# Graph layer kernel: edges of the expert gate grouped by sets of destination tiles, and all four experts inside the edge loop

## The chip, the cores and the metric

The kernel runs on one core of one Trainium2 chip, as a single launch. The metric is device microseconds of the whole kernel; before the change the median of three runs is 9803.3 us (9803.19 to 9812.32).

## The reference, cut to what matters

The kernel computes two layers on 6250 nodes of 256 channels (graph attention, a hyperbolic mixer, mixtures of experts, edge attention over 200,000 edges, and more). The change touches one part of the first layer: a mixture of four experts whose gate is itself a graph attention over 131,072 edges between 8192 rows. The kernel holds 6250 rows, padded to 49 tiles of 128, and clamps or ignores what lies beyond them. Cut to the essentials:

```python
h = (x_flat @ W_gat).reshape(M, HEADS, NUM_EXPERTS)          # 4 heads x 4 experts
a_src = (h * att_src).sum(-1); a_dst = (h * att_dst).sum(-1)
e = leaky_relu(a_src[src] + a_dst[dst], 0.2)
ee = exp(e - e_max[dst]); denom = segment_sum(ee, dst)
msg = h[src] * (ee / denom[dst])[:, :, None]
agg = segment_sum(msg, dst) + b_gat
scores = layernorm(agg, ln_gamma, ln_beta).reshape(M, HEADS, NUM_EXPERTS).mean(1)
w = softmax(top_k(scores, 2))
for ei in range(4):
    g = where(topk_i == ei, w, 0).sum(-1)
    out += g[..., None] * (gelu(x @ W1[ei] + b1[ei]) @ W2[ei] + b2[ei])
```

`src` and `dst` are random; nothing orders the 131,072 edges by `dst` on the way in. The four experts' outputs do not depend on the gate; only the weights with which they are added do.

## The kernel before, in words

The program is a row of blocks, each written by hand for the five engines with semaphores between them; a barrier of all engines stands between two blocks. So a block lasts as long as its slowest engine. The order is: load x; `layernorm_phase` (ln0); `gather_phase` (a first block that makes a table and a second that gathers rows from it with GpSimd's indirect DMAs); `mixer_phase` (a first block of statistics, a second that does the work, on seven groups of seven tiles); `norm_phase` (ln1); `gate_phase`; `experts_phase` as "moe0"; then layer 1, which the change does not touch.

`gate_phase` has four parts.

- The first block (gate1) projects all rows to 16 values and two logits per head, writes the 80-byte source rows (`stable`, 20 floats a node) to DRAM and takes each edge's destination apart by shifts and comparisons.
- The edge loop (gate2) takes the edges as they come, in 128 groups of 8 steps of 128 edges. For each group GpSimd gathers 8 times 128 source rows (L1144). SyncE sends a row of destination numbers to all partitions; VectorE compares it with the lane number (`rpick`, L1214); TensorE looks up the destination logits with 48 products of 100 columns (`psel`, L1310); VectorE picks one of 25 tiles (`tile_hot`, `prod`, `ad`) and makes the weights' logits, ScalarE the exponentials. VectorE then makes a one-hot row of 1050 numbers for each step (`pick`, L1239) and spreads the messages, split in three bf16 parts, over six blocks of 20 columns (`wide`, L1256). TensorE adds the group into PSUM with 8 x 3 x 3 = 72 products of 350 columns (`sums`, L1320): each edge is multiplied against all 1050 destinations of one of six blocks. TensorE's program adds a group as soon as `wide` of that same group is there.
- In the first 49 pairs of groups the loop also carries one tile of experts 0 and 1: `hidden` (L1292), Gelu on ScalarE (L1165), `down` (L1301), a copy on ScalarE (`y`, L1170) and a store to DRAM (`early`).
- gate4 and gate3 turn the sums back and make the weights (`gates`).

`experts_phase` "moe0" computes experts 2 and 3 over all rows, reads the stored outputs of experts 0 and 1 back and adds all four to `k.X`.

GpSimd computes the addresses of its own DMAs: an indirect DMA moves 128 rows, one for each partition's index. In ln0, in the first block of `gather_phase`, in `mixer_phase`, ln1 and gate1 GpSimd has nothing or a few fills to do.

## Time and profile before

| what | us |
|---|---|
| median of three runs | 9803.3 |
| the profiled execution: its own time | 9795.94 |
| its span | 9794.3 |
| PE busy, share | 7896.6 (81%) |
| DVE busy, share | 6610.0 (67%) |
| POOL busy, share | 3186.8 (33%) |
| ACT busy, share | 2384.0 (24%) |

The page's strip of 40 slices (245 us each) shows the stages as plateaus: PE at nine tenths with POOL at five in the seventh to fourteenth slice is the edge loop, and the same pair of plateaus later is layer 1's edge stage. The shares of the table are averages over stages with different limits, so the change has to be read stage by stage: a view by windows, cut at the barriers between blocks, gives each stage's length and what each engine did in it.

### The profile page before, as it was taken

To read this page: it belongs to the slowest core of one execution; us is meant where nothing else is said; L and a number is where in the kernel's file an instruction comes from. 1 tells how busy PE (TensorE), PEld (TensorE's weight loads), DVE (VectorE), ACT (ScalarE), POOL (GpSimd) and SP (SyncE) were. 2 spreads that over 40 slices of the span, in tenths; PEclk is the share of its full clock that TensorE was granted. 3 is DMA by queue.
4 is the path that set the end of the run, shared out by engine and by line. 5 is a ranking of instruction groups with operands and counts; after the bars stand their busy time and mean duration, and the time that the engine had idled before them with its cause. 6 is when DMAs were issued, how large, how long until landed. Compare 5 with 4: busy or idle time off the path is not lost. (4 is left out here: it accounts for less than half of the span.)

```text
span 9794.3 us, 159719 instructions
## 1 busy us (share of the span) xinstructions
PE 7896.6 (81%) x45913; PEld 5519.3 (56%) x45913; DVE 6610.0 (67%) x11200; ACT 2384.0 (24%) x5038; POOL 3186.8 (33%) x2986
## 2 busy tenths in 40 slices
PE   4288759999999979677875788888888888778595
PEld 3144448888888856325653455555555555556363
DVE  5346657777777953797764788888888888733222
ACT  3024311111111012113431233333333333222121
POOL 0400025555555620000000455555555555400202
PEclk7699869999999989899997899999999999999797
DMA  1100011111111120000003555555555555600222
GB/s 52 35 3 0 0 28 27 27 27 27 29 29 27 24 45 31 33 0 1 0 8 128 155 168 167 166 166 167 166 168 165 167 166 167 160 36 0 98 75 78
DMA packets 520339, 738.64 MB, mean 75 GB/s; under 512 B 170261, under 2 KB 374023, under 8 KB 518715
## 3 DMA queue, kind: packets, MB, share of 16 engines
q0 software_dynamic: 177856, 476.11, 17.9%
q1 hardware_dynamic: 342395, 261.45, 9.0%
q8 instruction: 45, 0.74, 0.0%
q14 instruction: 43, 0.35, 0.0%
HBM read 656.66 MB, written 81.72 MB: 75 GB/s over the span
## 5 line engine op out<-in xcount | busy, mean ns | idle before, releaser
L2451 POOL DMA_INDIRECT kept_XT<-ktable,edge_coli x1248 | 1307.5, 1048 | 1046.6 <-PE edge_pacc L2575 706.9
L1320 PE MATMUL gate_sums<-gate_pick,gate_wide 128*120 128x350 bf16 x9216 | 1407.5, 312 | 115.8 <-DVE gate_wide L1256 115.8
L1144 POOL DMA_INDIRECT gate_gs<-gate_stable,gate_idx x1024 | 1161.4, 1134 | 957.6 <-DVE gate_idx L1208 667.0
L1320 PEld LDWEIGHTS gate_sums<-gate_pick,gate_wide 128*120 128x120 bf16 x9216 | 1215.7, 133 | 284.7 <-issue 131.0
L2542 PE MATMUL edge_pq<-kept_X,edge_MT 128*128 x3312 | 964.3, 424 | 66.5 <-issue 33.1
L2575 PE MATMUL edge_pacc<-kept_XT,edge_M 128*128 128x264 f32 x2448 | 916.8, 461 | 0.0
L2652 ACT ACTIVATE sums_acc<-edge_pacc x1632 | 638.5, 391 | 1131.0 <-PE edge_pacc L2575 1105.8
L2542 PEld LDWEIGHTS edge_pq<-kept_X,edge_MT 128*128 128x128 f32 x3312 | 513.0, 192 | 486.2 <-issue 476.2
L2574 PE MATMUL edge_pacc<-edge_zb 128*128 128x264 bf16 x1632 | 486.7, 298 | 191.2 <-DVE kept_XT L2771 181.7
L2451 POOL DMA_INDIRECT edge_rest<-ktable,edge_coli x416 | 446.8, 1074 | 309.4 <-PE edge_pacc L2575 194.6
L2574 PEld LDWEIGHTS edge_pacc<-edge_zb 128*128 128x128 bf16 x1632 | 161.9, 99 | 647.8 <-issue 641.5
L2708 DVE TENSOR_TENSOR kept_XT<-kept_XT,edge_pep 128x1024 f32<-128x1024 f32 x312 | 381.1, 1221 | 192.0 <-PE edge_pep L2522 172.1
L2715 DVE TENSOR_TENSOR kept_XT<-kept_XT,edge_pq 128x512 f32<-128x512 f32 x622 | 412.9, 685 | 144.0 <-PE edge_pq L2542 119.5
L2624 ACT ACTIVATE edge_MT<-edge_pmt 128x512 f32<-128x512 f32 x414 | 247.3, 597 | 882.0 <-PE edge_pmt L2529 880.2
L2575 PEld LDWEIGHTS edge_pacc<-kept_XT,edge_M 128*128 128x128 f32 x2448 | 409.8, 209 | 44.4 <-issue 14.0
L1239 DVE TENSOR_SCALAR gate_pick<-gate_iota_lo,gate_lo 128x1050 bf16<-128x1050 f16 x1024 | 425.2, 491 | 0.8
L1256 DVE TENSOR_TENSOR gate_wide<-gate_hot,gate_m 128x960 bf16<-128x960 f32 x384 | 421.9, 1154 | 4.4
L2722 DVE TENSOR_REDUCE edge_S<-kept_XT 128x32 f32<-128x1024 f32 x311 | 379.5, 1220 | 16.1
L2771 DVE TENSOR_TENSOR kept_XT<-kept_XT 128x1024 f32<-128x1024 f32 x306 | 355.6, 1218 | 0.0
L2529 PE MATMUL edge_pmt<-kept_ident,edge_M 128*128 128x128 f32 x1656 | 262.5, 281 | 102.3 <-ACTq L2630 78.5
L1170 ACT ACTIVATE gate_y<-gate_ey 128x512 f32<-128x512 f32 x49 | 29.4, 599 | 1123.1 <-PE gate_ey L1301 1123.1
L1732 PE MATMUL kv_pS<-kv_feat,kv_v 128*33 128x512 f32 x784 | 202.5, 609 | 120.2 <-DVE kv_feat L1644 120.2
(575 smaller groups left out, 13815.0 us busy)
## 6 DMA issues: line engine op xcount, KB each, us to landing
edge_attr<-in_edge_attr SPq DMA_DIRECT2D x1664, 32.0 KB
gate_row<-gate_rows SPq DMA_DIRECT2D x130, 256.0 KB
edge_mask<-step_mask SPq DMA_DIRECT2D x824, 28.2 KB
kept_XT<-ktable,edge_coli POOLq DMA_INDIRECT x1248
gate_gs<-gate_stable,gate_idx POOLq DMA_INDIRECT x1024
kept_XT<-in_L_ffn_w SPq DMA_DIRECT2D x16, 1024.0 KB, 9.4
early_experts<-gate_y SPq DMA_DIRECT2D x49, 256.0 KB, 2.2
moe_ey<-early_experts SPq DMA_DIRECT2D x14, 896.0 KB, 6.7
```

What stands on the lines that cost most here:

```text
L1144: nc.gpsimd.indirect_dma_start(gs[:, g[1] % 2, u, :], None, stable, bass.IndirectOffsetOnAxis(ap=idx[:, g[1] % 2, u:u + 1], axis=0)).then_ ...
L1239: last = nc.vector.tensor_scalar(pick[:, g[1] % 2, u, :], iota_lo[:], steps(lo, g, 1, u), None, ALU.is_equal)
L1256: last = nc.vector.tensor_tensor(wide[:, b, r].rearrange("p u (h c) -> p u h c", c=MW), hot[:].unsqueeze(3).to_broadcast((P, U0, RH, MW)), ...
L1320: last = nc.tensor.matmul(sums[0:RW, c, 0:RB], wide[:, g[1] % 2, r, u, :], pick[:, g[1] % 2, u, c * RB:(c + 1) * RB], start=False, stop=False)
L2451: nc.gpsimd.indirect_dma_start(kv(g, h)[:, n % HG, H1:], None, ktable, bass.IndirectOffsetOnAxis(ap=coli[:, g[1] % 2, n:n + 1], axis=0)).t ...
L2542: last = nc.tensor.matmul(pq[:, m, j % 2 * D:(j % 2 + 1) * D], MT[:, q % 2, j, :], qf[:, bass.ds(r[0], D)], start=True, stop=True)
L2574: nc.tensor.matmul(pacc[:, bass.ds(r[1], VP)], zb[:, 0:P], zb[:], start=True, stop=False, skip_group_check=True)
L2575: nc.tensor.matmul(pacc[:, bass.ds(r[0], VP)], M[:, g[1] % 2, n, :], kv(g, h)[:, j, 0:VP], start=False, stop=False, skip_group_check=True) ...
L2652: nc.scalar.activation(accf[:, bass.ds(r[3], VP)], pacc[:, bass.ds(r[2], VP)], ACT.Copy).then_inc(flushed.sem, 1)
L2708: nc.vector.tensor_tensor(k4, k4, ep.unsqueeze(2).to_broadcast((P, 4, H1, D1)), ALU.add).then_inc(biased.sem, 1)
L2715: nc.vector.tensor_tensor(k2, k2, pq[:, m].rearrange("p (j c) -> p j c", c=D), ALU.mult).then_inc(q_used.sem, 1)
L2722: chain(nc.vector.tensor_reduce(S[:, b, :, 4 * q:4 * q + 4].rearrange("p h j -> p j h"), key_rows(g, q).rearrange("p j (h c) -> p j h c", ...
```

## The change

1. A new block, `places_phase`, runs right after x is loaded. It gives each edge a place in an order by window: destination tile t belongs to window t mod 9, so a window holds 6 tiles at most; edges with a destination beyond the kernel's rows go along with a mark that selects nothing. VectorE marks each window's members, a running sum (scan) for each of nine windows numbers them, and TensorE adds up the partitions' counts. Each window begins at a multiple of 512 places, which gives 132 groups of 1024 places instead of 128.
2. 1024 indirect DMAs of GpSimd, `send`, each write 128 rows of 12 bytes (source, row within the tile, which of six tiles) to their places. They are dealt out over the existing blocks: 96 in ln0, 64 in the first block of `gather_phase`, 64 and 512 in the mixer's two blocks, 32 in ln1, and the last 256 in gate1, which then reads the ordered list back, turns it with 48 transposes, copies it with ScalarE, and writes the rows that the loop broadcasts.
3. In the loop a step of 128 edges now meets one window. The lookup is 24 products of 24 columns, the sums are 24 products of 128 columns whose place in PSUM comes from a register loaded from `windows`. `pick` is one operation over 8 x 128 elements instead of eight over 1050; `prod` and its reduction cover 6 tiles instead of 25; ScalarE makes a widened copy of the one-hot row in bf16 (`hotx`) and `wide` multiplies two bf16 operands.
4. Every group of the first 98 carries two experts of a tile, so all four are done in the loop: `hidden` of this group, `down` of the group before, then the lookup of the next group and the sums of the group before. VectorE adds the bias (`y`) in place of ScalarE's copy.
5. `experts_phase` "moe0" is gone; `combine_phase` reads four stored outputs per tile (25.7 MB in all, twice what was read before) and adds them with the weights. `gather_phase` reads `k.XT` in place, without ScalarE's copy.

TensorE's program inside the loop before (a pair of groups, with a tile): `eh` and `ey` are the experts' first and second product, `psel` the lookup, `sums` the sums.

```order
L1292 MATMUL gate_eh<-kept_XT,gate_w 128x128
L1292 MATMUL gate_eh<-kept_XT,gate_w 128x128 x7
L1292 MATMUL gate_eh<-kept_XT,gate_w 128x128 [waits gate2_gelus]
L1310 MATMUL gate_psel<-gate_T,gate_rpick 128x100 [waits gate2_sel_used]
L1310 MATMUL gate_psel<-gate_T,gate_rpick 128x100 x47
L1320 MATMUL gate_sums<-gate_pick,gate_wide 120x350 [waits gate2_widened,gate2_picked]
L1320 MATMUL gate_sums<-gate_pick,gate_wide 120x350 x71
```

The same place after, one group of the pair (the second is the same with the other two experts):

```order
L1476 MATMUL gate_eh<-kept_XT,gate_w 128x128 [waits gate2_gelus]
L1476 MATMUL gate_eh<-kept_XT,gate_w 128x128 x7
L1485 MATMUL gate_ey<-gate_w,gate_hid 128x256 [waits gate2_y_ready]
L1485 MATMUL gate_ey<-gate_w,gate_hid 128x256 x7
L1494 MATMUL gate_psel<-gate_T,gate_rpick 128x24
L1494 MATMUL gate_psel<-gate_T,gate_rpick 128x24 x10
L1504 MATMUL gate_sums<-gate_pick,gate_wide 120x128 x12
```

The 72 wide products became two times 12, `ey` moved from the end of every second group into every group ahead of the lookup, and the sums are those of the group before.

VectorE in the loop before, from the logits to the end of a group:

```order
L1234 TENSOR_TENSOR gate_msg<-gate_msg,gate_ad 128x8x4 [waits gate_order]
L1239 TENSOR_SCALAR gate_pick<-gate_iota_lo,gate_lo 128x1050
L1241 TENSOR_TENSOR gate_hot<-gate_iota_hi,gate_hi 128x48
L1247 TENSOR_TENSOR gate_msg<-gate_gs,gate_msg 128x8x16 [waits gate2_exps,gate_order]
L1208 COPY gate_idx<-gate_si 128x8
L1256 TENSOR_TENSOR gate_wide<-gate_hot,gate_m 128x960 [waits gate_order]
```

and after (`y` is there only with a tile):

```order
L1416 TENSOR_TENSOR gate_msg<-gate_msg,gate_ad 128x8x4 [waits gate_order]
L1420 TENSOR_TENSOR gate_pick<-gate_along,gate_lo 128x1024
L1427 TENSOR_TENSOR gate_y<-gate_ey,gate_b 128x512 [waits gate2_y_stored,gate2_y_done]
L1432 TENSOR_TENSOR gate_msg<-gate_gs,gate_msg 128x8x16 [waits gate2_exps]
L1392 COPY gate_idx<-gate_si 128x8
L1442 TENSOR_TENSOR gate_wide<-gate_hotx,gate_m 128x960 [waits gate2_spread_out,gate_order]
```

Eight operations over 1050 elements became one over 1024, and `idx`, which releases GpSimd's gathers two groups ahead, stands behind `y`.

GpSimd in the mixer's second block after; before, the block held the three fill rows alone:

```order
L878 MEMSET mix_blk 128x128
L881 MEMSET mix_blk 32x32 [waits mix_made]
L881 MEMSET mix_blk 32x32 x3
L239 DMA gate_slots<-places_chunk 135168x3 [waits places_fetched1]
L239 DMA gate_slots<-places_chunk 135168x3 x7
L226 DMA places_chunk<-gate_moves 128x128 [waits places_sent0]
L239 DMA gate_slots<-places_chunk 135168x3 x24
```

The last four rows stand there sixteen times: 512 sends, and a load of the next list for every 32.

The diff, cut to its core:

```diff
+def send(nc, pool, places, n):
...
+    for c in range(first, first + n // CHUNK):
+        pool.wait_ge(places.fetched[c % 3], 16 * (c // 3 + 1))
+        for u in range(CHUNK):
...
+            nc.gpsimd.indirect_dma_start(places.slots, bass.IndirectOffsetOnAxis(ap=places.chunk[:, c % 3, u, 3:4].bitcast(I32), axis=0),
+                                         places.chunk[:, c % 3, u, 0:3], None, bounds_check=SL - 1, oob_is_err=False).then_inc(places.sent[c % 3], 16)
+def places_phase(nc, k, a, places):
...
+                for j in range(NW):
+                    chain(nc.vector.tensor_tensor_scan(run[:, j % 2], one[:], member[:, j], 0.0, ALU.mult, ALU.add))
+                    chain(nc.vector.copy_predicated(place[:], member[:, j, 1:].bitcast(I32), run[:, j % 2, 1:]))
...
 def gate_phase
+            @block.gpsimd
+                def _(pool):
+                    send(nc, pool, places, S0 - places.done)
...
+                        nc.scalar.activation(hotx[:], hot[:].unsqueeze(3).to_broadcast((P, U0, RH, MW)), ACT.Copy).then_inc(spread_out.sem, 1)
...
-                        for u in range(U0):
-                            last = nc.vector.tensor_scalar(pick[:, g[1] % 2, u, :], iota_lo[:], steps(lo, g, 1, u), None, ALU.is_equal)
+                        nc.vector.tensor_tensor(pick[:, g[1] % 2], along[:].unsqueeze(1).to_broadcast((P, U0, P)),
+                                                steps(lo, g).unsqueeze(2).to_broadcast((P, U0, P)), ALU.is_equal).then_inc(picked.sem, 1)
...
-                                for c in range(3):
-                                    last = nc.tensor.matmul(sums[0:RW, c, 0:RB], wide[:, g[1] % 2, r, u, :], pick[:, g[1] % 2, u, c * RB:(c + 1) * RB],
+                                last = nc.tensor.matmul(sums[0:RW, bass.ds(r[u // 4], P)], wide[:, g[1] % 2, r3, u, :], pick[:, g[1] % 2, u, :],
...
-                experts_phase(nc, k, "moe0", w1[2:], b1[2:], w2[2:], b2[2:], E0 - 2, lambda e, t: gates[:, bass.ds(t, 1), e + 2], k.X,
+def combine_phase(nc, k, early, gates, dst):
...
+                for i in range(NG):
+                    dve.wait_ge(fetched[i % 2], (i // 2 + 1) * 16 * E0)
+                    for e in range(E0):
+                        for t in range(GT):
+                            last = nc.vector.scalar_tensor_tensor(x, y[:, i % 2, e, t, :], gates[:, i * GT + t, e:e + 1], x, ALU.mult, ALU.add)
```

## Rows read from the trace of the kernel before

**Rows 1.** Windows by stage: start:end, length, busy by engine (count), PE clock, DMA share, GB/s

```profile
23.00:166.00 143.00, 45.06 (x196) 39.84 (x196) 69.72 (x308) 72.73 (x161) 0.00 (x0) 0.74 0.00 0
166.00:257.00 91.00, 53.65 (x196) 43.73 (x196) 68.84 (x35) 11.77 (x7) 0.00 (x0) 0.77 0.27 79
...
567.00:1241.00 674.00, 518.01 (x1456) 288.55 (x1456) 402.52 (x288) 278.94 (x370) 0.68 (x5) 0.92 0.00 1
...
1284.00:1384.00 100.00, 44.01 (x199) 42.91 (x199) 23.32 (x43) 13.52 (x9) 0.04 (x1) 0.52 0.16 24
1384.00:3539.00 2155.00, 2027.40 (x17766) 1830.13 (x17766) 1671.12 (x3716) 290.89 (x667) 1162.95 (x1028) 0.99 0.13 28
...
3587.00:3963.00 376.00, 345.49 (x1232) 236.91 (x1232) 135.68 (x217) 80.02 (x119) 0.00 (x0) 0.97 0.13 41
```

**Rows 2.** The edge loop in two windows: with expert tiles, then without them

```profile
1395.00:3111.00 1716.00, 1633.22 (x14209) 1478.81 (x14208) 1291.65 (x2872) 284.24 (x638) 904.60 (x797) 1.00 0.13 28
3111.00:3537.00 426.00, 393.00 (x3555) 350.83 (x3555) 378.40 (x842) 6.65 (x29) 250.37 (x222) 0.99 0.12 23
```

**Rows 3.** Costliest groups of the page, section 5, for the edge loop

```profile
L1320 PE MATMUL gate_sums<-gate_pick,gate_wide 128*120 128x350 bf16 x9216 | 1407.5, 312 | 115.8 <-DVE gate_wide L1256 115.8
L1144 POOL DMA_INDIRECT gate_gs<-gate_stable,gate_idx x1024 | 1161.4, 1134 | 957.6 <-DVE gate_idx L1208 667.0
...
L1239 DVE TENSOR_SCALAR gate_pick<-gate_iota_lo,gate_lo 128x1050 bf16<-128x1050 f16 x1024 | 425.2, 491 | 0.8
```

**Rows 4.** Timeline of one group without a tile: start, length, engine, line, [idle before]

```profile
3408.47 3.29 DVE L1256 TENSOR_TENSOR gate_wide<-gate_hot,gate_m 128x960 bf16<-128x960 f32 x3
...
3408.65 2.28 PE L1310 MATMUL gate_psel<-gate_T,gate_rpick 128*128 128x100 bf16 x48
...
3410.76 1.83 POOL L1144 DMA_INDIRECT gate_gs<-gate_stable,gate_idx  x1 [0.31 <-issue]
...
3411.91 10.95 PE L1320 MATMUL gate_sums<-gate_pick,gate_wide 128*120 128x350 bf16 x72 [0.98 <-DVE gate_wide L1256]
```

**Rows 5.** Timeline of a group with a tile

```profile
2027.48 3.61 PE L1301 MATMUL gate_ey<-gate_w,gate_hid 128*128 128x256 f32 x16
...
2030.93 3.73 PE L1292 MATMUL gate_eh<-kept_XT,gate_w 128*128 x32
```

**Rows 6.** Timeline of the gathers of layer 0's graph attention beside VectorE

```profile
278.97 2.02 DVE L592 TENSOR_TENSOR g_prod<-g_row,g_al 128x1792 f32<-128x1792 f32 x1
279.87 1.95 POOL L567 DMA_INDIRECT g_left<-g_left_logits,g_iall  x1 [0.31 <-issue]
281.14 3.19 DVE L596 TENSOR_REDUCE g_mix<-g_prod 128x448 f32<-128x1792 f32 x1
282.13 0.96 POOL L566 DMA_INDIRECT g_row<-g_table,g_iall  x1 [0.30 <-issue]
```

**Rows 7.** Source view of the scatter by an index at L3051 (ns min/median/max)

```profile
L3051 POOL DMA_INDIRECT slots_in<-last_B,top_slot x49: 982/982/1039, 9135.9 to 9197.7; - x49
```

**Rows 8.** Timeline of VectorE over 1024 elements a partition, in the gate's first block

```profile
1361.97 0.69 DVE L1053 TENSOR_SCALAR gate_hi<-gate_lo 128x1024 bf16<-128x1024 f32 x1
1362.70 5.00 DVE L1055 SCALAR_TENSOR_TENSOR gate_hi<-gate_lo,gate_hi 128x1024 bf16<-128x1024 f32 x4
```

**Rows 9.** VectorE by line and form: a scan and a predicated copy

```profile
L3198 DVE COPY_PREDICATED kept_XT<-ex_mask,ex_const 128x1024 f32<-128x1024 int32 x16 | 20.9, 1304 | 0.5
...
L3026 DVE TENSOR_TENSOR_SCAN route_T<-route_one,route_pc 128x49 f32<-128x49 f32 x8 | 1.3, 236 | 0.0
```

**Rows 10.** VectorE by line and form in the mixer's second block

```profile
L895 DVE RECIPROCAL kept_XT<-kept_XT 128x896 f32<-128x896 f32 x14 | 80.5, 5753 | 0.5
...
L899 DVE TENSOR_TENSOR kept_XT<-kept_XT 128x896 f32<-128x896 f32 x28 | 30.6, 1092 | 1.0
```

**Rows 11.** DMA issues of the first 40 us: KB and us to landing

```profile
kept_X<-in_x SPq DMA_DIRECT2D x1, 6272.0 KB, 20.9
```

**Rows 12.** Timeline at the end of the experts' stage

```profile
3959.45 2.86 DVE L1556 SCALAR_TENSOR_TENSOR kept_X<-moe_y,L_gates,kept_X 128x256 f32 x7
```

More of the change, by code:

```diff
@@ L54 @@
 U0 = 8
-RL = 1050
 RH = 6
-TH = 25
-assert RL * RH >= N and 256 * TH >= N and 3 * 512 >= RL
+NW = 9
+RL = NW * P
+assert RL * RH >= NP
+BE = U0 // 2 * P
+SG = 132
+assert SG % 2 == 0 and SG * 2 >= (E0_EDGES + NW * (BE - 1)) // BE
+SL = SG * U0 * P
+CHUNK = 32
 E_EDGES = 200000
@@ L200, in _, with __init__ @@
                                               base=N - 1, pattern=[[-P, NT]], channel_multiplier=-1))
-def layernorm_phase(nc, k, name, src, keep=None, scale=None, shift=None, ball=None):
+class Places:
+    def __init__(self, nc, k, es):
+        s = Scope(nc, es, "places")
+        self.slots, self.moves, self.windows = k.dram("gate_slots", (SL, 3)), k.dram("gate_moves", (P, S0, 4)), k.dram("place_windows", (1, SG + 2, 4), I32)
+        self.chunk = s.sb("chunk", [P, 3, CHUNK, 4])
+        self.fetched = [s.pool_dma_sem(f"fetched{b}") for b in range(3)]
+        self.sent = [s.pool_dma_sem(f"sent{b}") for b in range(3)]
+        self.done = 0
@@ L324, in _ @@
                             last.then_inc(transposed.sem, 1)
+            if places is not None:
+                @block.gpsimd
+                def _(pool):
+                    send(nc, pool, places, 96)
             if keep is not None:
@@ L441, in _ @@
                         last.then_inc(transposed, 1)
+            if places is not None:
+                @block.gpsimd
+                def _(pool):
+                    send(nc, pool, places, 32)
             if keep is not None:
@@ L472, in groups @@
         def groups(eng, group):
-            with eng.Fori(0, NG // 2) as n:
-                group(n, 0, n * 2)
-                group(n, 1, n * 2 + 1)
-            group(NG // 2, 0, NG - 1)
-        assert NG % 2 == 1
+            for g in range(NG):
+                group(g // 2, g % 2, g)
         with nc.Block() as block:
@@ L499, in _ @@
                 stored[1].wait(sp, NG // 2)
-            @block.scalar
-            def _(act):
-                for x in copied:
-                    x.open(act)
-                def group(n, b, g):
-                    projected[b].wait(act, n)
-                    nc.scalar.activation(xs[:, b], k.XT[:, :, bass.ds(g * GC, GC)], ACT.Copy).then_inc(copied[b].sem, 1)
-                groups(act, group)
+            @block.gpsimd
+            def _(pool):
+                send(nc, pool, places, 64)
             @block.tensor
@@ L1131, in steps, with windows_of @@
                 return x[:, at:at + n] if g[0] is None else x[:, bass.ds(at, n)]
+            def windows_of(g):
+                at = group(g)
+                row = windows[:, at:at + 1, :] if g[0] is None else windows[:, bass.ds(at, 1), :]
+                tops = ((NW - 1) * P,) * 2 + ((NW - 1) * RH * GH,) * 2
+                return load_row(nc, mybir.EngineType.PE, row.rearrange("p o r -> p (o r)"), tops)
             with nc.Block() as block:
@@ L1200, in _ @@
                 def _(dve):
-                    for x in (indexed, turned, sel_used, logits, picked, widened):
+                    for x in (indexed, turned, sel_used, logits, picked, widened, spotted, y_ready):
                         x.open(dve)
                     dve.wait_ge(made, 4)
+                    dve.wait_ge(weights, 64 * E0)
                     chain = Chain(dve, order)
@@ L1266, in body @@
                         weights_of(g)
-                        places(g)
+                        lanes(g)
+                        if end:
+                            results(after(g, -1))
                         messages(g)
@@ L1436, in _, with experts_phase @@
                     nc.scalar.activation(t4[:, 3], t4[:, 3], ACT.Exp).then_inc(asteps, 1)
[L1439 removed]
+def combine_phase(nc, k, early, gates, dst):
+    with ExitStack() as es:
+        s = Scope(nc, es, "combine")
+        y = s.sb("y", [P, 2, E0, GT, D])
+        fetched = [s.sem(f"fetched{b}") for b in range(2)]
+        used, order = s.sem("used"), s.sem("order")
+        with nc.Block() as block:
+            @block.sync
+            def _(sp):
+                for i in range(NG):
+                    if i >= 2:
+                        sp.wait_ge(used, i - 1)
+                    for e in range(E0):
+                        sp.dma_start(y[:, i % 2, e], early[e, i * GC:(i + 1) * GC, :].rearrange("(t p) d -> p t d", p=P)).then_inc(fetched[i % 2], 16)
+            @block.vector
+            def _(dve):
+                chain = Chain(dve, order)
+                for i in range(NG):
+                    dve.wait_ge(fetched[i % 2], (i // 2 + 1) * 16 * E0)
+                    for e in range(E0):
+                        for t in range(GT):
+                            x = dst[:, i * GT + t, :]
+                            last = nc.vector.scalar_tensor_tensor(x, y[:, i % 2, e, t, :], gates[:, i * GT + t, e:e + 1], x, ALU.mult, ALU.add)
+                        chain(last)
+                    dve.sem_inc(used, 1)
+def experts_phase(nc, k, name, w1d, b1d, w2d, b2d, parts, gate, dst, too=None):
     FC = F0 // P
```

483 lines of the change are left out of this document (295 added, 188 removed).

## The prediction

> **What bounds the kernel now.** I read the strip of the page first: two plateaus with TensorE at nine tenths. Then I cut the run at its barriers [rows 1]. A block lasts as long as its slowest engine, so the total is a sum of lengths, and each part of the change is charged to one block. The edge loop is the longest of the blocks touched, 2155 us; the experts' stage behind it takes 376, gate1 100, the mixer's second block 674. In the loop TensorE is busy 2027 of 2155 us, at a granted clock of 0.99, its upper level of 2.4 GHz.
>
> The loop alone, in two windows [rows 2]: 98 groups with tiles in 1716 us are 17.5 us each, 30 without in 426 are 14.2 each. The costliest rows [rows 3] say what fills them: 9216 products of 350 columns, 72 a group, one run of 72 taking 10.95 us, and the lookup's 48 taking 2.28 [rows 4]. GpSimd's gathers cost 1.134 us each with 0.3 of issue between two, 8 x 1.43 = 11.5 us a group, and it then waits for the next indices (667 us in all). So TensorE bounds the loop, VectorE is right behind (378 of 426 us, 12.6 a group), and GpSimd is third at 11.5.
>
> **What sets a GpSimd DMA's price.** This decides the forecast, since the change adds 1024 of them and leaves the loop's in place. Next to a VectorE operation with two SBUF inputs a gather that began at 279.87 lasts 1.95 us; next to a reduction, with one input, one lasts 0.96 [rows 6]. In the loop the gather beside `wide`, again with two inputs, takes 1.83 [rows 4]. So a gather waits while such an operation runs: about 1 us lost per 2.02 us of operation in rows 6, 0.9 per 3.29 in rows 4, say four tenths. Undisturbed a gather takes 0.96 + 0.30 = 1.26 us; a scatter by an index, the nearest row to a `send`, started 49 times between 9135.9 and 9197.7, 61.8 / 48 = 1.287 us each, 0.982 of it busy [rows 7].
>
> The Trainium skill says this of the port pair of the two engines (SBUF — State Buffer, section "SBUF: two separate sides"): it is an exclusive lock, held for the whole instruction, and a VectorE operation takes it in a two-port mode, or with two SBUF inputs against a GpSimd operation that reads SBUF. The rows agree for two inputs. That rule reaches further in one place, which is the second rival below.
>
> **The change, block by block.**
>
> *The new block* is all added, nothing lies beside it. On 1024 elements a simple VectorE operation takes 0.69 us and one with two tensors 1.25 [rows 8]. It has some 10 simple ones (7 us), 6 of two tensors (7.5), 9 memberships (6), then nine pairs of a scan and a predicated copy. The copy is 1.30; a scan over 49 elements is 0.236 [rows 9], so 1024 lie between 1.25 (rows 8's price) and 0.236 x 1024 / 49 = 4.9; I take 2.5, since a short operation is mostly fixed cost. Pairs: 9 x 3.8 = 34. Loading 1 MB takes 5 us and writing 2 MB of moves 9, at about the 300 KB/us of x's load (6272 KB in 20.9 us [rows 11]); counts, ScalarE's last sum and barriers 13. Sum 82 us; with the scan's bounds 70 to 105.
>
> *The sends.* ln0 lasts 143 us and gets 96 sends and 3 to 5 list loads, which I price as sends: 100 x 1.287 = 129, hidden. The block at 166 lasts 91 and gets 66 x 1.287 = 85, hidden; so are 64 in the mixer's first block, and 32 in ln1 just fit. The removed copies of ScalarE were no bound there: nothing. The mixer's second block gets 528 x 1.287 = 680 us against 674 [rows 1], and there VectorE works. Each of its 14 halves has ten operations of two inputs at 1.09 us [rows 10], 153 us, and the additions to x some 38 more; 0.4 x 190 = 76 us of stall. So 680 + 76 = 756: +82 us. Bounds: +6 with no stall, +196 if all 190 are lost.
>
> gate1 gets 256 sends and 6 loads: 262 x 1.287 = 337 us, VectorE nearly idle (23 us busy). Then, one after the other: the last landing and 1.6 MB read (10 us), 48 transposes at the 3.73 / 16 = 0.23 us of an fp32 product of 128 columns [rows 5] (11), copies and the store of rows (7). 365 against 100: +265 us. This cover is missing altogether; 768 sends are nearly hidden and 256 are not.
>
> *The loop.* TensorE per group with a tile: 3.73 + 3.61 for two experts [rows 5], 24 lookups at 2.28 / 48, 1.1 us, 24 sums, between that price (1.1) and that of the old ones (10.95 / 72, 3.7); they have 128 columns for 350, so 1.4. 9.9 us. VectorE: 12.6, minus eight `pick` (8 x 0.49 = 3.9), plus one of 1.25, minus half of `rpick` and three quarters of `prod` and its reduction (2.4 by my count), plus `y` 0.7: 8.3. ScalarE's additions lie behind neither. What is left is GpSimd, whose 8 gathers are unchanged: 10.1 us if undisturbed, 11.5 as now. `wide` still has two SBUF inputs, and `pick` now has two as well (1.25 us of them), where it had one. I take 11.4. TensorE's waits go; GpSimd's are late next.
>
> Does GpSimd get its indices in time? `idx` of two groups ahead stands behind landing (2 us), logits (1.1), `pick` 1.25, `y` 0.7 and a few short ones: some 6 us after a group's last gather, while GpSimd issues the next group for 11. Yes. 132 x 11.4 = 1505, and 23 around it (13 now, 10 for twice the weights): 1528 against 2155, -627 us. Bounds: 10.1 gives 1356, 13 gives 1739.
>
> `wide` now has 16-bit operands on both sides. By the Trainium skill (VectorE: DVE Perf Modes, "What auto-detection actually checks") a two-source operation on 16-bit tensors with step one yields two results a cycle. No row of before shows one. By that rule VectorE holds the port less and a group costs about 11.1, 40 us less in all; rows 4 alone leave it at 11.4.
>
> *The last stage.* 376 us go. In its place: 25.7 MB at 300 KB/us are 12 us for each of seven groups, and 196 additions at 2.86 / 7 = 0.41 us [rows 12] 11.5. Load and additions overlap: 8 x 12 + 5 = 101 us, -275.
>
> **Sum.** 82 + 82 + 265 - 627 - 275 = -473 us. The profiled execution took 9795.94 us with a span of 9794.3, so 9323 us; it is 7 us under the median of the runs shown, which gives 9330.
>
> **Rivals.**
>
> 1. *The loop closes on TensorE or ScalarE.* `hidden` of the next group waits for this group's Gelus, these stand behind the exponential, that behind the gathers; from there Gelus and table loads take about 4 us and TensorE's 9.9 nearly fill the rest. For it: TensorE at 95% in rows 2 has the same fp32 products. Against it: by my count 0.9 us are free. At 13 us in 98 groups: +157, 9490 us.
> 2. *Reciprocals block the sends too.* The skill's rule names the two-port modes, which a one-source operation on fp32 in SBUF could be in. Here: 28 reciprocals of 5.7 us and 14 half as long in the mixer's second block [rows 10], 200 us in which no address is written, some 150 net: 9480 us. Against it: the one-input reduction of rows 6 let a gather pass.
> 3. *GpSimd undisturbed.* 10.1 us a group and no stall in the mixer: -172 - 76, 9080 us; half of it, 9205. Against it: rows 4.
> 4. *Slower.* Sends dearer than the scatter of rows 7: 12-byte pieces over 1.6 MB, or a queue that fills. The blocks hide only what fits, so past 1.287 each 0.1 us costs 26 us in gate1, 53 in the mixer and up to 20 elsewhere. 473 us are eaten at about 1.8 us a send; at 2.5, 10,040 us. For it: 1.83 and 1.95 exist. Against it: those lasted as long as one neighbour, and rows 7 is a scatter of the same 128 rows.
>
> **Chances.** Forecast (9230 to 9430) 58%; rival 1 15%; rival 2 8%; rival 3 13%; rival 4 4%; the rest 2%. Its own range aside, the 8-in-10 range goes from half of rival 3, 9190, to rivals 1 and 2, 9530. A measurement of this kernel tells 0.2% (20 us) from nothing: faster 0.95, within it 0.01, slower 0.04.
>
> **What would show each step.** The new block 70 to 105 us long; sends 0.98 us busy where VectorE is idle, more in the mixer's second block, and that block 730 to 780 us long with its end at GpSimd; gate1 about 365 with TensorE and VectorE waiting for the sends. In the loop no gather waits for `idx`, GpSimd's period is 11.4 us with and without a tile, `wide` at 1.1 or at 0.6 us; the combining stage near 100 us. Wrong I would be where groups with a tile are clearly longer than those without (rival 1), reciprocals stand beside sends of over 3 us (rival 2), or sends in gate1 last over 1.1 us (rival 4).

## The result, and the profile after

The changed kernel takes 9245.2 us (median of four runs, 9236.45 to 9263.67) against 9803.24 us: a ratio of 0.9433, 95% interval 0.9419 to 0.9447, or 558 us less. The forecast was 9330 us in a range of 9190 to 9530. The profiled execution took 9236.45 us with a span of 9234.8.

| what | before | after |
|---|---|---|
| PE busy, share | 7896.6 (81%) | 6596.3 (71%) |
| DVE busy, share | 6610.0 (67%) | 5932.0 (64%) |
| POOL busy, share | 3186.8 (33%) | 4202.9 (46%) |
| ACT busy, share | 2384.0 (24%) | 2645.8 (29%) |

The stages of the changed kernel, in a view by windows cut at its barriers (columns as in [rows 1]: start:end, length, busy time of PE, PEld, DVE, ACT and POOL, granted clock, DMA share, GB/s):

```profile
22.40:98.10 75.70, 1.00 (x4) 0.93 (x4) 59.20 (x63) 11.61 (x20) 2.87 (x6) 1.00 0.16 63
98.10:244.00 145.90, 45.42 (x196) 39.89 (x196) 72.53 (x308) 72.83 (x161) 96.81 (x101) 0.65 0.03 3
...
645.00:1374.00 729.00, 519.09 (x1456) 289.14 (x1456) 403.33 (x289) 279.45 (x371) 562.90 (x533) 0.89 0.03 4
1374.00:1419.80 45.80, 19.67 (x98) 17.30 (x98) 37.21 (x153) 15.49 (x23) 31.78 (x34) 0.65 0.03 3
1419.80:1772.10 352.30, 49.83 (x247) 48.54 (x247) 14.54 (x32) 18.80 (x21) 253.45 (x263) 0.50 0.08 9
1772.10:3263.50 1491.40, 1069.89 (x11070) 984.81 (x11070) 990.67 (x2609) 627.38 (x1245) 1120.32 (x1060) 0.88 0.27 51
...
3313.10:3413.50 100.40, 0.00 (x0) 0.00 (x0) 80.65 (x198) 0.61 (x1) 0.00 (x0) 0.50 0.80 256
3413.50:9234.80 5821.30, 4702.49 (x24425) 2951.63 (x24425) 4062.22 (x6211) 1610.73 (x3668) 1896.63 (x1844) 0.93 0.38 110
```

Read against [rows 1], the account by block is:

| block | before | after | difference | forecast |
|---|---|---|---|---|
| places | none | 75.7 | +76 | +82 |
| ln0 | 143 | 145.9 | +3 | 0 |
| gather's first block | 91 | 91 (244 to 335) | 0 | 0 |
| mixer, second block | 674 | 729 | +55 | +82 |
| ln1 | 43 | 45.8 | +3 | 0 |
| gate1 | 100 | 352.3 | +252 | +265 |
| edge loop | 2155 | 1491.4 | -664 | -627 |
| experts' stage, combining | 376 | 100.4 | -276 | -275 |
| everything behind (same code) | 5831 | 5821.3 | -10 | 0 |

The rows of the table give -561; gate4 and gate3, between the loop and the combining, are 2 us longer, and the stretch from gather's second block to the end of the mixer's first block, which now holds 64 sends, lasts 311 us, as before (310.5).

The two groups of the page's costliest list that belong to GpSimd (count; busy us, mean ns of one; idle before them):

```profile
L1325 POOL DMA_INDIRECT gate_gs<-gate_stable,gate_idx x1056 | 1119.4, 1060 | 356.9 <-issue 336.7
L239 POOL DMA_INDIRECT gate_slots<-places_chunk x1024 | 1052.3, 1028 | 346.3 <-issue 310.4
```

The gathers of [rows 3] waited 667 us for their indices; now 337 of 357 us of idle time is the issue of the next gather and 20 the wait before the first. GpSimd bounds the loop: 8 x (1.060 + 0.32) = 11.0 us a group. From the first product of the first group's `ey` to the last product of the last group's, 97 groups with tiles take 1072.7 us, 11.06 each. That stretch also holds the last group's own run of products, 3.3 us, so a period is really 11.02; the periods with a tile in the table below are all measured the same way and are all about 0.04 us too long, which leaves their differences as they are. The 34 intervals behind them take 374.1 us, 11.0 each. The two windows, as in [rows 2]:

```profile
1790.90:2893.50 1102.60, 936.71 (x9459) 864.23 (x9459) 756.43 (x1976) 586.75 (x1178) 847.52 (x795) 0.99 0.28 54
2893.50:3263.50 370.00, 133.19 (x1611) 120.58 (x1611) 234.24 (x634) 40.63 (x67) 271.88 (x261) 0.57 0.20 32
```

TensorE's granted clock is 0.99 in the first window, its upper level, and 0.57 on average in the second, near its lower level; there it is busy 133 of 370 us, for 937 of 1103 in the first. The period is the same, which shows again that TensorE does not bound the loop.

One group with a tile, from the timeline (start, length, engine, line; columns as in [rows 4]):

```profile
2303.37 1.22 DVE L1420 TENSOR_TENSOR gate_pick<-gate_along,gate_lo 128x1024 bf16<-128x1024 f16 x1
2303.58 1.83 POOL L1325 DMA_INDIRECT gate_gs<-gate_stable,gate_idx  x1 [0.31 <-issue]
...
2305.71 0.95 POOL L1325 DMA_INDIRECT gate_gs<-gate_stable,gate_idx  x1 [0.30 <-issue]
...
2306.32 3.83 PE L1476 MATMUL gate_eh<-kept_XT,gate_w 128*128 x32 [1.72 <-ACT gate_hid L1347]
...
2307.12 1.79 DVE L1442 TENSOR_TENSOR gate_wide<-gate_hotx,gate_m 128x960 bf16<-128x960 bf16 x3
...
2309.99 3.62 PE L1485 MATMUL gate_ey<-gate_w,gate_hid 128*128 128x256 f32 x16
...
2313.45 0.75 PE L1494 MATMUL gate_psel<-gate_T,gate_rpick 128*128 x24
...
2314.33 1.55 PE L1504 MATMUL gate_sums<-gate_pick,gate_wide 128*120 128x128 bf16 x24
```

The three `wide` products, 3.29 us in [rows 4], take 1.79. A gather that begins under `pick` lasts 1.83 us, another one 0.95. It ends 0.82 us after `pick` does (2303.37 + 1.22 = 2304.59; 2303.58 + 1.83 = 2305.41). That number comes back in the gathers' stalls below. The kernel before had it too: in [rows 6] the operation ends at 280.99 and the gather at 281.82, 0.83 later; in [rows 4] 3411.76 and 3412.59.

### The profile page after: what moved, and what is told of

Read it like the earlier page. It is cut to its first block and busy times, and to the rows that moved or that the text cites. A ratio compares the mean times of both kernels' runs of the same rounds, so it can differ in the third digit from the quotient of the medians.

```text
span 9234.8 us, 146190 instructions
## 1 busy us (share of the span) xinstructions
PE 6596.3 (71%) x38037; PEld 4441.2 (48%) x38038; DVE 5932.0 (64%) x10124; ACT 2645.8 (29%) x5520; POOL 4202.9 (46%) x4080
## 5 line engine op out<-in xcount | busy, mean ns | idle before, releaser
L1325 POOL DMA_INDIRECT gate_gs<-gate_stable,gate_idx x1056 | 1119.4, 1060 | 356.9 <-issue 336.7
L239 POOL DMA_INDIRECT gate_slots<-places_chunk x1024 | 1052.3, 1028 | 346.3 <-issue 310.4
L1476 PE MATMUL gate_eh<-kept_XT,gate_w 128*128 (+1 forms) x3136 | 386.3, 283 | 145.7 <-ACT gate_hid L1347 145.6
L1476 PEld LDWEIGHTS gate_eh<-kept_XT,gate_w 128*128 128x128 f32 x3136 | 368.0, 196 | 158.5 <-ACT gate_hid L1347 80.3
L1485 PE MATMUL gate_ey<-gate_w,gate_hid 128*128 128x256 f32 x1568 | 354.8, 379 | 2.6 <-ACT gate_hid L1347 2.6
L605 PE MATMUL ln_pt<-kept_ident,ln_rows 128*128 128x128 f32 x490 | 94.2, 371 | 360.8 <-DVE ln_rows L572 360.7
L1485 PEld LDWEIGHTS gate_ey<-gate_w,gate_hid 128*128 128x128 f32 x1568 | 290.4, 190 | 38.2 <-ACT gate_hid L1347 2.8
```

Source lines behind the costliest of these rows:

```text
L239: nc.gpsimd.indirect_dma_start(places.slots, bass.IndirectOffsetOnAxis(ap=places.chunk[:, c % 3, u, 3:4].bitcast(I32), axis=0), places.chu ...
L1325: nc.gpsimd.indirect_dma_start(gs[:, g[1] % 2, u, :], None, stable, bass.IndirectOffsetOnAxis(ap=idx[:, g[1] % 2, u:u + 1], axis=0)).then_ ...
L1476: last = nc.tensor.matmul(eh[:, e, f * P:(f + 1) * P], w1[:, 2 * (g[1] % 2) + e, c, f * P:(f + 1) * P], k.XT[:, c, tile_at(g)], start=c == ...
L1485: last = nc.tensor.matmul(ey[:, e, :], hid[:, g[1] % 2, e, f, :], w2[:, 2 * (g[1] % 2) + e, f, :], start=f == 0, stop=f == FC - 1)
```

## The experiments

Ten kernels, each the changed kernel with one thing altered unless said otherwise. Differences are between ratios to the kernel before, run on the same chip, times 9803 us; a ratio is uncertain by about 0.0016, a difference of two by some 20 us. half_gathers leaves out half of the messages, so it shows only times.

| run | ratio | against the changed kernel | loop period with / without tile, us |
|---|---|---|---|
| changed kernel | 0.9433 | | 11.06 / 11.0 |
| wide_f32 | 0.9555 | +120 | 11.84 / 12.3 |
| pick_steps | 0.9354 | -77 | 10.38 / 10.5 |
| pick_twice | 0.9452 | +19 | 11.26 / 11.2 |
| pick_long | 0.9576 | +140 | 12.16 / 12.1 |
| half_gathers | 0.9152 | -275 | 9.35 / 8.2 |
| dealt | 0.9360 | -72 | |
| early_weights | 0.9417 | -16 | |
| steps_later | 0.9341 | -90 | 10.41 / 10.5 |
| best4 | 0.9262 | -168 | 10.42 / 10.5 |
| sends_late (timed once) | 1.0062 | +617 | |

### Does GpSimd alone bound the loop?

```diff
-                        for u in range(U0):
+                        for u in range(U0 // 2):
                             nc.gpsimd.indirect_dma_start(gs[:, g[1] % 2, u, :], None, stable,
```

> Only four of a group's eight gathers are made; the other four steps' rows are zeros filled once ahead of the loop, so half of the messages are left out. Everything else is as in the changed kernel. Theory (GpSimd alone bounds the loop, TensorE with its 9.75 us of products is next in groups with tiles, VectorE with about 7.5 in those without): 98 groups fall from 11.25 to about 10.0 us and 34 from 10.9 to about 7.7, -122 - 109, 9015 us. Rival (the round through exponential, Gelu and the experts' first product closes at about 11 us already): groups with tiles stay at 11 us, only -110 to -130 in all, 9125 us.

Windows of the loop with a tile and without one in half_gathers:

```profile
1809.20:2716.20 907.00, 893.78 (x9297) 835.87 (x9297) 724.20 (x1931) 575.58 (x1161) 399.88 (x388) 1.00 0.26 61
2716.20:2998.00 281.80, 135.50 (x1662) 122.77 (x1661) 232.02 (x647) 43.14 (x69) 133.29 (x130) 0.60 0.18 37
```

275 us less, for 230 expected. With tiles TensorE is busy 894 of 907 us at 9.35 us a group (10.0 expected); without, VectorE is the busiest with 232 of 282, at 8.2 a group for 7.7 expected. So the next bound with tiles is TensorE, as the theory said, 1.7 us under GpSimd; without them it is 2.8 us away. The round through exponential, Gelu and the experts' first product closes in 9.35 us, so it was not what held the changed kernel at 11.06: the 1.7 us that `eh` waits for the Gelus in the timeline above is slack.

### The 16-bit product

```diff
-                        nc.scalar.activation(hotx[:], hot[:].unsqueeze(3).to_broadcast((P, U0, RH, MW)), ACT.Copy).then_inc(spread_out.sem, 1)
...
-                            last = nc.vector.tensor_tensor(wide[:, b, r].rearrange("p u (h c) -> p u h c", c=MW), hotx[:], m3[:, r].unsqueeze(2).to_broadcast((P, U0, RH, MW)), ALU.mult)
+                            last = nc.vector.tensor_tensor(wide[:, b, r].rearrange("p u (h c) -> p u h c", c=MW), hot[:].unsqueeze(3).to_broadcast((P, U0, RH, MW)), m3[:, r].unsqueeze(2).to_broadcast((P, U0, RH, MW)), ALU.mult)
```

> Undoes one part: VectorE's three wide products read the one-hot rows in fp32 again, broadcast as they are read, and ScalarE's widened bf16 copy is dropped. Theory (a two-input VectorE operation keeps GpSimd from writing addresses until it ends, plus 0.83 us for the gather that was under way; GpSimd bounds the loop): each wide product goes from 0.60 to about 1.09 us, one gather a group beside them goes from about 1.1 to 1.8 us, the loop's group from 11.2 to about 12.1 us, 132 x 0.9 = +119, 9355 us. Rival (stalls cost nothing because something else closes the round): within 20 us of 9245. Rival (VectorE held back by its own work): it has 7.5 + 1.5 = 9.0 us of 11.2, so no change from that.

From its timeline:

```profile
2307.50 3.35 DVE L1438 TENSOR_TENSOR gate_wide<-gate_hot,gate_m 128x960 bf16<-128x960 f32 x3
2308.59 0.94 POOL L1325 DMA_INDIRECT gate_gs<-gate_stable,gate_idx  x1 [0.30 <-issue]
2309.84 1.82 POOL L1325 DMA_INDIRECT gate_gs<-gate_stable,gate_idx  x1 [0.30 <-issue]
```

+120 us, the 119 of the theory. Of the two gathers, one begins at 2308.59, at the end of the first of three operations of about 1.1 us, and pays nothing; the next begins inside the third, which ends at 2310.85, and ends 0.81 us after it. VectorE's work rose by 1.5 us a group and still left it idle, so it is the port and not VectorE's time that costs. The three products by line (count; busy, mean ns), of this kernel and then of the changed one:

```profile
L1438 DVE TENSOR_TENSOR gate_wide<-gate_hot,gate_m 128x960 bf16<-128x960 f32 x396 | 440.1, 1165 | 4.5
```

```profile
L1442 DVE TENSOR_TENSOR gate_wide<-gate_hotx,gate_m 128x960 bf16<-128x960 bf16 x396 | 237.0, 653 | 4.5
```

### What a stall is: a share of time, or one operation's rest?

First one more two-input operation a group, then the same work in one operation of double length:

```diff
+                        nc.vector.tensor_tensor(twice[:, g[1] % 2], along[:].unsqueeze(1).to_broadcast((P, U0, P)),
+                                                steps(lo, g).unsqueeze(2).to_broadcast((P, U0, P)), ALU.is_equal)
                         nc.vector.tensor_tensor(pick[:, g[1] % 2], along[:].unsqueeze(1).to_broadcast((P, U0, P)),
```

> pick is made twice, once more into a tile that nobody reads: one two-input operation of 1.22 us more a group, right ahead of the first. Theory (full stop while such operations run, a gather getting through only every second one): +0.9 to +1.2 us a group, 9245 + 119 to 158 = 9365 to 9405 us, and a second gather of about 1.8 us in each group. Rival (four tenths of the time of two-input operations, as the forecast priced it): +0.5 us a group, 9310 us. Rival (no bound on GpSimd): within 20 us of 9245.

Timeline of pick_twice:

```profile
2302.11 1.23 DVE L1421 TENSOR_TENSOR gate_twice<-gate_along,gate_lo 128x1024 bf16<-128x1024 f16 x1
2302.24 1.91 POOL L1326 DMA_INDIRECT gate_gs<-gate_stable,gate_idx  x1 [0.30 <-issue]
2303.26 1.22 DVE L1423 TENSOR_TENSOR gate_pick<-gate_along,gate_lo 128x1024 bf16<-128x1024 f16 x1
2304.46 0.94 POOL L1326 DMA_INDIRECT gate_gs<-gate_stable,gate_idx  x1 [0.30 <-issue]
```

+19 us where the theory said +119 to +158 and the forecast's own rate +65: both missed. By the time alone +19 can hardly be told from nothing; the period, 0.2 us longer, shows that it is small. The gather that the first operation holds up ends at 2304.15, in the middle of the second, 0.81 us after the first ended; the next starts as the second ends. So its last 0.8 us do not need the port. As I read it, what it needs is a moment near its beginning, and it gets that in the break between two operations; the next run tests this.

```diff
-                        nc.vector.tensor_tensor(pick[:, g[1] % 2], along[:].unsqueeze(1).to_broadcast((P, U0, P)),
-                                                steps(lo, g).unsqueeze(2).to_broadcast((P, U0, P)), ALU.is_equal).then_inc(picked.sem, 1)
+                        nc.vector.tensor_tensor(pick[:, g[1] % 2], along[:].unsqueeze(1).unsqueeze(1).to_broadcast((P, 2, U0, P)),
+                                                steps(lo, g).unsqueeze(1).unsqueeze(3).to_broadcast((P, 2, U0, P)), ALU.is_equal).then_inc(picked.sem, 1)
```

> pick and its idle copy are made by one two-input operation over 2 x 1024 elements (about 2.4 us) where the kernel with pick made twice has two of 1.22 us back to back: VectorE has the same work, only the number of breaks differs. Theory A (a gather needs the port for a moment about 0.1 us after its start and runs its last 0.83 us without it; it gets the port in the break between two operations, so what counts is what is left of the one operation that it meets): the gather beside pick lasts about 3.1 us instead of 1.8, +1.1 to 1.3 us a group against the changed kernel, 9245 + 145 to 170 = 9390 to 9415 us. Theory B (a gather loses a share of the time in which two-input operations run, four tenths of it): the same as with pick made twice, 9258 to 9310 us.

Timeline of pick_long:

```profile
2621.54 2.28 DVE L1420 TENSOR_TENSOR gate_pick<-gate_along,gate_lo 128x2048 bf16<-128x2048 f16 x1
2621.75 2.90 POOL L1325 DMA_INDIRECT gate_gs<-gate_stable,gate_idx  x1 [0.30 <-issue]
```

+140 us (145 to 170 expected) for the same elements in one operation, against +19 in two. The gather ends at 2624.65, 0.83 us after the operation. Theory A stands; the share of time falls.

### Eight short operations of one input instead of one of two

```diff
-                        nc.vector.tensor_tensor(pick[:, g[1] % 2], along[:].unsqueeze(1).to_broadcast((P, U0, P)),
-                                                steps(lo, g).unsqueeze(2).to_broadcast((P, U0, P)), ALU.is_equal).then_inc(picked.sem, 1)
+                        for u in range(U0):
+                            last = nc.vector.tensor_scalar(pick[:, g[1] % 2, u, :], along[:], steps(lo, g, 1, u), None, ALU.is_equal)
+                        last.then_inc(picked.sem, 1)
```

> pick is made by eight operations of one SBUF tensor and one number a partition (128 elements each) in place of one operation of two tensors (1.22 us). Theory (only two-input operations hold GpSimd up): the gather of 1.8 us beside pick falls to 0.95, a group from 11.15 to about 10.3 us, 132 x 0.85 = -112 us, 9133 us. Rival 1 (a one-input operation of 16-bit operands, in a faster mode, holds the gather up as well): one gather of about 1.7 us stays, within 30 us of 9245. Rival 2 (the eight cost VectorE more than 1.22 us and the weights and messages come late): VectorE up by over 1 us a group, no gain since idx or the landing is late.

```profile
2302.80 1.39 DVE L1421 TENSOR_SCALAR gate_pick<-gate_along,gate_lo 128x128 bf16<-128x128 f16 x8
2303.04 0.99 POOL L1325 DMA_INDIRECT gate_gs<-gate_stable,gate_idx  x1 [0.30 <-issue]
```

The gather beside the eight operations lasts 0.99 us and the mean of all 0.981, for 1.060; -77 us for an expected -112: a group fell by 0.68 us and not by 0.85, and the loop ends 83 us earlier in the trace.

The run changed two things at once, the number of inputs and the length of an operation (eight of 0.24 us for one of 1.22), so it does not show that one input frees the port. The kernel before speaks against that reading. Its own `pick` had one input too, also of 16 bits, in operations of 0.49 us, and this is its timeline:

```profile
3488.76 3.32 DVE L1239 TENSOR_SCALAR gate_pick<-gate_iota_lo,gate_lo 128x1050 bf16<-128x1050 f16 x8
3489.68 1.31 POOL L1144 DMA_INDIRECT gate_gs<-gate_stable,gate_idx  x1 [0.30 <-issue]
```

All 136 gathers of that loop that begin under this `pick` last over 1.02 us, 1.21 in the median, where an undisturbed one takes 0.955; under `rpick`, again one 16-bit input and 0.48 us, the median is 1.15. So an operation of one 16-bit input held the gathers as well. What pick_steps shows is that pieces of 0.24 us let them pass; a one-input operation of full length was not run.

I put what was left of the period down to a wait for indices: the page books 47 us of GpSimd's idle time to them. So VectorE's order was changed too:

```diff
-                        lanes(g)
                         if end:
                             results(after(g, -1))
...
                         index(after(g, 2))
+                        lanes(g)
```

> pick in eight one-input operations and, besides, VectorE's order changed: y, then the message product and the indices of two groups ahead, and only then pick. Theory (with pick in eight, GpSimd's first gather of a group begins 0.28 us after the copy of its indices and waits for it, 27 us in all beyond the first; 10.0 us of gathers and issue are the floor of a group): the indices come 1.4 us earlier, the waits go, a group from 10.38 (with a tile) and 10.8 (without) to about 10.2, so 25 to 40 us under pick in eight steps alone, 9125 to 9140 us against 9165 to 9175. Rival (what is left of the period is the landing or the port, not the indices): the same as pick in eight steps within 10 us.

-90 against -77, the same within the uncertainty, and the period did not move (10.41 for 10.38). The theory fell, and it was a misreading. The gather behind the indices, in steps_later:

```profile
2306.22 0.17 DVE L1392 COPY gate_idx<-gate_si 128x8 int32 x1
2306.43 0.94 POOL L1325 DMA_INDIRECT gate_gs<-gate_stable,gate_idx  x1 [0.30 <-DVE gate_idx L1392]
```

Its idle time is 0.30 us, that of every issue; only its name went to `idx`, because that event came last. Some 90 such rows in pick_steps make the 27 us that I took for a wait. Over the undisturbed 8 x (0.945 + 0.30) = 9.96 us some 0.4 are left: 0.29 are shorter stalls (8 x 0.036), mostly beside `wide` and `rpick` (1.04 to 1.30 us for single gathers), and 0.12 are a longer issue behind a group's first gather, 0.42 us on average.

### The sends: hidden or not

```diff
-                send(nc, pool, places, 512)
```

> None of the 512 sends in the mixer's second block, all 768 that are left in gate1. Theory (sends hold up nothing but GpSimd's own block end): the mixer's second block falls from 729 to 674 us, its length before the change, and gate1 rises by 512 x 1.275 and 16 list loads to about 1013 us, so 9245 - 55 + 661 = 9851 us. Rival (the sends also slow the mixer's VectorE, which shares the port pair with GpSimd): the block falls below 674 us, or its VectorE operations become shorter than 1.09 us.

End of the mixer's second block in the changed kernel, then in sends_late:

```profile
1314.97 2.86 DVE L1038 SCALAR_TENSOR_TENSOR kept_X<-mix_ft,mix_node,kept_X 128x256 f32<-128x256 f32 x7
...
1362.97 0.97 POOL L239 DMA_INDIRECT gate_slots<-places_chunk  x1 [0.30 <-issue]
...
1373.54 2.38 DVE L551 BATCH_NORM_STATS2 ln_stats<-kept_X 128x6 f32<-128x256 f32 x7 [55.71 <-PEq L151]
```

```profile
1315.55 2.86 DVE L1037 SCALAR_TENSOR_TENSOR kept_X<-mix_ft,mix_node,kept_X 128x256 f32<-128x256 f32 x7
1320.84 2.39 DVE L551 BATCH_NORM_STATS2 ln_stats<-kept_X 128x6 f32<-128x256 f32 x7 [2.43 <-PEq L151]
```

9866.7 us, timed once, for an expected 9851. Without sends the block is 677 us from barrier to barrier, before the change 674, and VectorE's last operation stands at the same distance from the start (672.8 us with 512 sends, 674.6 without). So the sends slow nothing of the mixer; they only make it wait 55 us for GpSimd at its end. In gate1 they lie open, and its products begin 612 us later.

> 64 sends more in the mixer's first block (128), 32 fewer in its second (480), so 224 instead of 256 in gate1. Theory (sends count only where GpSimd ends a block; the first block has 75 us of slack at 1.275 us a send, the second ends 55 us after VectorE, gate1 lies open): the first block +7, the second -42, gate1 -42, so -77 us, 9168 us. Rival (sends in the first block hold its engines back or the second block's end is its compute at 715 us or more): -35 us or less, 9210 us.

```diff
-                send(nc, pool, places, 64)
+                send(nc, pool, places, 128)
...
-                send(nc, pool, places, 512)
+                send(nc, pool, places, 480)
```

-72 us for -77. By the barriers: first block +14.8 (+7 expected), second -40.5, gate1 -40.9. The first block of the mixer now ends with GpSimd, and this is what the barrier shows:

```profile
652.80 0.97 POOL L239 DMA_INDIRECT gate_slots<-places_chunk  x1 [0.31 <-issue]
661.43 0.36 SPq L872 DMA_DIRECT2D mix_wr<-in_L_mix_w_res  x1
```

7.7 us pass from the end of the last send to the next block (in the changed kernel's second block 9.6, 1363.94 to 1373.5), against 2.4 where VectorE was last. Moving the bound to GpSimd cost that too. It is not the same everywhere: behind ln1's 32 sends the next block begins after 3.6 us (1415.44 to 1419.07), and what sets the length was not tested.

### The weights of the loop

```diff
+                    for e in range(E0):
+                        sp.dma_start(w1[:, e], a["L0_ffn_W1"][e].rearrange("(k p) f -> p k f", p=P)).then_inc(weights, 16)
...
                     all_sent(places, sp)
```

This is SyncE's program in gate1; the loads of `w2`, `b1` and `b2` moved with that of `w1`.

> The four experts' weights and biases are loaded in gate1, ahead of its wait for the sends, instead of at the loop's start. Theory (the loop's first 19 us are a wait for these loads alone): -17 to -20 us, 9227 us. Rival (the first gathers and rows need that time anyway): -5 us or less.

The loop's first gather begins at 1774.84 instead of 1791.99 and its last sum at 3243.6 instead of 3260.3, so 17 us are saved at the start and kept to the end. Of the whole, the -16 us lie inside the uncertainty; the trace alone settles it.

### All together

> All that paid together: pick in eight one-input operations behind the indices, 128 / 480 / 224 sends in the mixer's two blocks and gate1, the experts' weights loaded in gate1. The parts by the runs so far: pick -82 and the order of VectorE another -25 to -40, sends -70, weights -17 at the loop's start. They lie in different blocks, so they add: -194 to -209 against 9245, 9036 to 9051 us. Rival (parts of one bound, not of different blocks): short of the sum by over 30 us, 9075 us or more.

9093.04 us, ratio 0.9262 (0.9246 to 0.9278), 152 us faster than the changed kernel by the medians and 168 by the ratios. The parts as measured add up to -165 to -178; what is missing from the expectation is the gain of VectorE's order that never came. So the parts do add, as far as 20 us can tell. One thing in the trace does not fit: the last sum of the loop is 161 us earlier (3098.9 for 3260.3), and the code behind it, unchanged, took 6001 us for 5975. Windows of the same 1500 us, late in layer 1, of the changed kernel and of best4, counted from the last sum:

```profile
7260.30:8760.30 1500.00, 1192.39 (x4955) 777.25 (x4955) 844.57 (x1410) 389.84 (x819) 461.93 (x444) 0.91 0.37 106
```

```profile
7098.90:8598.90 1500.00, 1190.37 (x4902) 778.84 (x4901) 847.98 (x1414) 385.29 (x815) 467.02 (x448) 0.89 0.37 104
```

TensorE does about 1% less in it, at a granted clock of 0.89 for 0.91. Whether that comes from the shorter loop stays open: kernels of nearly the same loop (pick_steps, 5994 us behind the loop; pick_twice, 5976) differ as well, and one profile each tells no cause.

## Why the prediction was right, and where it was not

The forecast of 9330 was 85 us too high. The sign, the blocks that gain and lose, and GpSimd as the loop's next bound held. What a VectorE operation costs a gather did not hold, neither the rate nor which operations cost anything; that the loop's period still came out near was luck.

- **The new block**: 75.7 us for 82. The scan, taken as 2.5 us between 1.25 and 4.9, is 2.295:

```profile
L350 DVE TENSOR_TENSOR_SCAN pl_run<-pl_one,pl_member 128x1025 f32<-128x1025 f32 x9 | 20.7, 2295 | 0.3
L351 DVE COPY_PREDICATED pl_place<-pl_member,pl_run 128x1024 f32<-128x1024 int32 x9 | 11.6, 1293 | 0.3
```

- **Sends hidden in ln0, the gather's first block, the mixer's first block and ln1**: right but for 3 us in each of ln0 and ln1. In ln1 GpSimd is now last, by 0.1 us; in ln0 ScalarE is, as before, with GpSimd done 19 us before the next block, and what the 3 us are was not traced.
- **The mixer's second block**: 729 us for 756, and its end is GpSimd's, as forecast. The step that was mis-sized is the stall, 76 us. The 512 sends have a mean of 1.080 us for 0.972 undisturbed, 55 us in all (a list load, 0.60 us busy, comes with every 32). The rate of four tenths is right only where such operations follow one another: between 737.13 and 743.48 six of 1.09 us let a send through every 2.12 us, 3 for 5.

```profile
L239 POOL DMA_INDIRECT gate_slots<-places_chunk x512 | 552.9, 1080 | 155.8 <-issue 155.8
```

```profile
738.14 1.09 DVE L1059 TENSOR_TENSOR mix_tmp_v<-mix_tmp_v,kept_XT 128x896 f32<-128x896 f32 x1
739.26 1.09 DVE L1059 TENSOR_TENSOR kept_XT<-kept_XT 128x896 f32<-128x896 f32 x1
739.38 1.82 POOL L239 DMA_INDIRECT gate_slots<-places_chunk  x1 [0.31 <-issue]
```

- **gate1**: 352 us for 365. The sends took 331 (337 forecast); the landing and the read 13.7 (10); 48 transposes 5.8 (11); the copies end with them.
- **The loop**: 1491 us for 1528. The period of 11.06 for 11.4 came out near, from wrong terms that offset each other. By its own rate the forecast gives `pick` 0.4 x 1.25 = 0.5 us of stall and `wide` its old 0.9, over 10.1 undisturbed. In fact `pick` costs 0.88 when a gather begins under it, 0.76 a group on average (100 us over 131 gathers), and the 16-bit `wide` 0.04 a group. The third term the forecast left out: it held that only two inputs stall a gather, and so put the old `pick` and `rpick`, one input of 16 bits each, at nothing. They cost the gathers of the kernel before 36 and 19 us, 0.4 a group, beside the 125 us of `wide`, and most of that went with the change. With `wide` in fp32 the loop would have had 11.84 to 12.3 us, over the forecast. The row of the 16-bit product decides it: 0.653 us for 960 elements, 1.165 in fp32. The Trainium skill's rule on this (VectorE: DVE Perf Modes, "What auto-detection actually checks") was weighed with 11.1 us a group and set aside for want of a row. The trace agrees with it, and its 40 us less would have put the forecast at 9290. The start of the loop cost 33 us over 132 periods where 23 were taken: 19 are the wait for weights. TensorE's 9.9 us (9.35 when it bounds the loop) and VectorE's 8.3 (756 / 98 = 7.7 busy) were near.
- **The last stage**: 100.4 us for 101. VectorE waits 14 us for the first landing. Behind it VectorE is busy 80.65 us, and waits for the 25.7 MB only some 5 us more, at 256 GB/s.

**The rivals.** Rival 1 (the loop closes on TensorE or ScalarE): groups with and without a tile take the same time, and half_gathers runs them at 9.35. Rival 2 (reciprocals block the sends): fell by the rows below, four sends of 0.97 us under one reciprocal. By the Trainium skill (SBUF — State Buffer, "SBUF: two separate sides") a two-port mode of one source would block them; here no fp32 reciprocal of 5.75 us held a send, while `rpick`, one source of 16 bits, did, as the old `pick` had: in the second fence a gather that begins under `rpick` ends at 2321.56, 0.81 us after it. Rival 3 (GpSimd undisturbed): 11.06 is not 10.1, but pick_steps shows that most of the way was to be had. Rival 4 (dear sends): 0.972 us each where VectorE rests, and 2.1 us to landing, 4.7 at most. Its 10,040 us for sends of 2.5 us does not follow from its own rates, which give 10,290 to 10,530.

```profile
725.74 5.75 DVE L1055 RECIPROCAL kept_XT<-kept_XT 128x896 f32<-128x896 f32 x1
725.85 0.97 POOL L239 DMA_INDIRECT gate_slots<-places_chunk  x1 [0.30 <-issue]
...
729.68 0.97 POOL L239 DMA_INDIRECT gate_slots<-places_chunk  x1 [0.30 <-issue]
```

```profile
2320.26 0.49 DVE L1397 TENSOR_SCALAR gate_rpick<-gate_row,gate_lane 128x1024 bf16<-128x1024 bf16 x1 [0.39 <-DVE gate_wide L1442]
2320.42 1.14 POOL L1325 DMA_INDIRECT gate_gs<-gate_stable,gate_idx  x1 [0.30 <-issue]
```

## What to carry to other kernels

Price work that is moved under other blocks by the engine that ends each block: 768 of 1024 sends cost 61 us in all, the 256 without cover 252. Where GpSimd issues DMAs beside VectorE, one long two-input operation is worse than two short ones of the same elements (+140 against +19 us here), and shorter pieces, or a two-input product with 16-bit operands, are worth more for the port that they free than for VectorE's own time. Do not take one input for harmless: the old `pick` held its gathers with one. Read an idle time by its length before its name: 0.30 us "for the indices" was the issue.

## What the runs showed of the hardware that was not expected

- A gather or send of GpSimd meets VectorE's operation only near its own beginning. A gather held up by a two-input operation ends 0.81 to 0.83 us after that operation does, a send 0.84 to 0.86, also when the next such operation is already running; undisturbed they last 0.94 to 0.98. A stall is what is left of one operation, not a share of their time. The Trainium skill (SBUF — State Buffer, "SBUF: two separate sides") calls the port pair an exclusive lock held for the whole instruction, and the length of the stall agrees: a gather of 2.90 us under an operation of 2.28.
- Two SBUF inputs are not the only form that holds a gather. Operations of one 16-bit input over 1024 or 1050 elements did too (`rpick` and the old `pick`, 0.48 and 0.49 us: gathers of 1.15 and 1.21 us in the median), fp32 reciprocals of 5.75 us did not, nor did fp32 reductions.
- The mixer's blocks that end with GpSimd's indirect DMAs hand over 7.7 and 9.6 us after the last one, ln1 after 3.6 us, a block that ends with VectorE after 2.4 us.
- A scan costs 2.295 us for 1025 elements, where a comparison of fp32 with one input takes 0.689 and a predicated copy 1.293.
- TensorE's mean granted clock fell from 0.99 to 0.57 within the loop when the experts' products ended. The same 24 sums went from 1.55 to 2.81 us, and the period stayed at 11 us.
